# Second router's logits as extra columns of the output product in a bidirectional attention layer

### Which function is being tuned?

```python
# layer 3, on xn = layernorm(x) and ctx
Sim = (xn @ w1)[:, :, None] + (ctx @ w2)[:, None, :] + einsum('bid,bjd->bij', xn * w3, ctx) + b_sim[0]
A = softmax(Sim, axis=2)
hq_hat = einsum('bij,bjd->bid', A, ctx)
Batt = softmax(max(Sim, axis=2), axis=1)
hc_hat = broadcast(einsum('bi,bid->bd', Batt, xn))
feats = concatenate([xn, hq_hat, xn * hq_hat, xn * hc_hat], -1)
x3 = x + tanh(g_xattn[1]) * (feats @ W_qv + b_qv)
# layer 4, on layernorm(x3)
logits = layernorm(x3) @ wg                 # 256 -> 8
probs = softmax(logits); idx = argmax(probs)
locations = cumsum(one_hot(idx), over tokens)   # slots of each expert, capacity 512
...
```

### What does the change do?

The router weights are folded into the other weights: for each of the eight 128-row blocks of `W_qv` the product with `wg_wide` is made once and stored as 8 more columns of `w_f`, and the bias gets 8 as well. `cw` and the folded `w_c` also get 8 columns that add x itself times `wg_wide` (`cw` zeros, `w_c` the weights), so that a tile's output product has 272 columns: 256 outputs, 8 logits of the layer's output, 8 logits of its input. VectorE multiplies the 16 by tanh(g) and the deviation of x and adds them. The scale by the inverse deviation of x3 moves behind the choice of the expert. Each tile now has a PSUM bank of its own, two in turn, and residual and read-out are per tile. The two weight tables are made at the start of the first router, from a transposed `W_qv` that is loaded there, where turns of the identity matrix had been. The products made ahead have 264 columns and are copied out one tile at a time.

```diff
     def on_tensor(pe, table, products_of_weights):
+        table(pe)
         turn_identity(nc, S, ps[7], idle_turns["scores"])
         pe.wait_ge(sc_s, 1)
         for j in range(2):
             ins = nc.tensor.transpose(ps_k[...], score[...], S["ident"][:])
         ins.then_inc(keyT_s, 1)
-        turn_identity(nc, S, ps[7], idle_turns["keys"])
+        products_of_weights(pe)
         pe.wait_ge(bit_s, 4)
...
-            if i == ROUNDS - 2:
-                table(pe)
...
+    def weight_loads(sp):
+        sp.dma_start(wg[:], T["wg"].rearrange("(h p) n -> p h n", p=P)).then_inc(turned_in, 16)
+        for k in range(HALVES):
+            for j in range(2):
+                sp.dma_start(ffn.spare[2 * k + j][:], T["W_qvT"][k * P:(k + 1) * P, 2 * j * D:2 * (j + 1) * D]).then_inc(turned_in, 16)
+        sp.dma_start(S["b_col"][:], T["b_qv"].rearrange("(h p) -> p h", p=P), allow_slow_non_contiguous=True).then_inc(turned_in, 16)
...
     def tables_on_tensor(pe):
-        pe.wait_ge(tab_s, 7)
-        pe.wait_ge(w_s, 64)
+        pe.wait_ge(tab_s, 2)
+        pe.wait_ge(turned_in, 96)
...
+    def weights_on_tensor(pe):
+        pe.wait_ge(mid_s, 2)
+        for i in range(4):
+            for h in range(HALVES):
+                at = (i * HALVES + h) * E
+                for k in range(HALVES):
+                    rows_of_w = ffn.spare[2 * k + i // 2][:, i % 2 * D + h * P:i % 2 * D + (h + 1) * P]
+                    nc.tensor.matmul(ps_ext[:, at:at + E], rows_of_w, wg_wide[:, k, 0:E], start=(k == 0), stop=(k == HALVES - 1))
+        pe.wait_ge(mid_s, 3)
+        at = 4 * HALVES * E
+        for k in range(HALVES):
+            ins = nc.tensor.matmul(ps_ext[:, at:at + E], S["b_many"][:, k, :], wg_wide[:, k, 0:E], start=(k == 0), stop=(k == HALVES - 1))
+        ins.then_inc(mid_ps, 1)
+
+    def weights_on_scalar(act):
+        act.wait_ge(mid_ps, 2)
+        nc.scalar.activation(w_f[:, :, :, D:WIDE], ps_ext[...], ACT.Copy).then_inc(aside.ext_s, 1)
+        nc.scalar.activation(b_qv[:, D:WIDE], ps_ext[:, 4 * HALVES * E:], ACT.Copy).then_inc(aside.ext_s, 1)
...
-        def scaled_logits(u):
-            dve.wait_ge(lg_ps, u + 1)
-            dve.wait_ge(rstd4_s, u + 1)
-            V.tensor_tensor(lgs[:], ps_lg..., rows[:, tiles_of(u), D + 1]..., ALU.mult).then_inc(lgs_s, 1)
+        def logits(u):
+            dve.wait_ge(more_s, QUAD * (u + 1))
+            V.tensor_tensor(lgs[:], more[u % 2][:, :, 0:E], more[u % 2][:, :, E:MORE], ALU.add).then_inc(lgs_s, 1)
...
-        def residual(q, j):
-            dve.wait_ge(out_ps, 2 * q + j + 1)
-            V.scalar_tensor_tensor(rows[:, pair, 0:D], ps_o[j][:]..., S["tanh_g"][:, 1:2], x_in..., ALU.mult, ALU.add).then_inc(x3_s, 1)
-            for t in (2 * j, 2 * j + 1):
-                V.bn_stats(...)
+        def residual(q, t):
+            n = q * QUAD + t
+            dve.wait_ge(out_ps, n + 1)
+            V.scalar_tensor_tensor(rows[:, n, 0:D], ps_o[t % 2][:, 0:D], S["tanh_g"][:, 1:2], x_in[q % 5][:, t, :],
+                                   ALU.mult, ALU.add).then_inc(x3_s, 1)
+            V.tensor_tensor(more[q % 2][:, t, :], ps_o[t % 2][:, D:D + MORE], factor[q % 4][:, t, :], ALU.mult).then_inc(more_s, 1)
+            V.bn_stats(stats4[:, t, :], rows[:, n, 0:D]).then_inc(st4_s, 1)
...
         def out_of_rows(q, t):
+            if n >= 2:
+                pe.wait_ge(more_s, n - 1)
-            M.matmul(here, aT[q % 2][:, t, :], cw[:, q * QUAD + t, :], start=True, stop=False)
+            M.matmul(ps_o[t % 2][:, 0:D + MORE], aT[q % 2][:, t, :], cw[:, n, :], start=True, stop=False)
             for h in range(HALVES):
-                M.matmul(here, ehqT[q % 2][:, h, cols], w_f[:, 2, h, :], start=False, stop=False)
+                M.matmul(ps_o[t % 2][:, 0:WIDE], ehqT[q % 2][:, h, t * P:(t + 1) * P], w_f[:, 2, h, :], start=False, stop=False)
...
-        def turn_result(q):      # eight transposes of x3; two ScalarE copies
-        def logits(u):           # sixteen products of 32 columns; one ScalarE copy
-        def logits_back(u):      # one transpose
```

More of the change, by code:

```diff
@@ L958, in __init__, with tiles_done @@
         self.w_t, self.cT_t = T["W_qv"][D:2 * D].rearrange("(h p) n -> p h n", p=P), T["ctxT"].rearrange("(h p) t -> p h t", p=P)
-        self.cT_in, self.cw_ps, self.cw_s = [sem(f"pa_cT{i}") for i in range(2)], sem("pa_cw_ps"), sem("pa_cw")
-    def pairs_done(self, products):
-        return products // 4
+        self.cT_in, self.cw_ps, self.cw_s, self.ext_s = [sem(f"pa_cT{i}") for i in range(2)], sem("pa_cw_ps"), sem("pa_cw"), sem("pa_w_ext")
+    def tiles_done(self, products):
+        return products // 2
     def load_weights(self, sp):
-        sp.dma_start(self.w_f[:, 1], self.w_t).then_inc(self.room_in[0], 16)
+        sp.dma_start(self.w_f[:, 1, :, 0:D], self.w_t).then_inc(self.room_in[0], 16)
     def load_turned(self, sp, q):
@@ L975, in products_on_tensor @@
             u, h = m // 2, m % 2
-            q, pair = u // QUAD + 2, u // 2
+            q = u // QUAD + 2
+            if m == 0:
+                pe.wait_ge(self.ext_s, 1)
             if m % (2 * QUAD) == 0:
@@ L979, in products_on_tensor, with copy_on_scalar @@
                 pe.wait_ge(self.room_in[group], 16 * self.LOADS[group])
-            if m % 4 == 0 and pair >= 4:
-                pe.wait_ge(self.cw_s, pair - 3)
-            ins = self.nc.tensor.matmul(self.banks[pair % 4][:, u % 2 * D:(u % 2 + 1) * D], self.room[q - 2][:, h, u % QUAD * P:(u % QUAD + 1) * P],
+            if h == 0 and u >= 4:
+                pe.wait_ge(self.cw_s, u - 3)
+            ins = self.nc.tensor.matmul(self.banks[u % 4][:, 0:WIDE], self.room[q - 2][:, h, u % QUAD * P:(u % QUAD + 1) * P],
                                         self.w_f[:, 1, h, :], start=(h == 0), stop=(h == HALVES - 1))
-            if m % 4 == 3:
+            if h == HALVES - 1:
                 ins.then_inc(self.cw_ps, 1)
[L987 to L990, removed]
+    def copy_on_scalar(self, act, u):
+        act.wait_ge(self.cw_ps, u + 1)
+        self.nc.scalar.activation(self.cw[:, 2 * QUAD + u, 0:WIDE], self.banks[u % 4][:, 0:WIDE], ACT.Copy).then_inc(self.cw_s, 1)
 def route_stage(nc, S, T, sem, sb, ps, aside):
@@ L1103, in on_scalar @@
                                      accum_out=count[i % 2][:, 2:3]).then_inc(cnta_s, 1)
-            while copied < aside.pairs_done(aside.FIRST + aside.EACH * i):
+            while copied < aside.tiles_done(aside.FIRST + aside.EACH * i):
                 aside.copy_on_scalar(act, copied)
                 copied += 1
-        while copied < aside.PAIRS:
+        while copied < aside.TILES:
             aside.copy_on_scalar(act, copied)
@@ L1194, in on_vector @@
         first_candidates(0)
+        weights(dve)
         dve.wait_ge(key_s, 1)
@@ L1673, in bidirectional_stage @@
     ehqT = two("ehqT", [P, HALVES, QT])
-    w_c = two("d_w_c", [P, QUAD, HALVES, D])
-    x3T = sb("d_x3T", [P, HALVES, QT])
+    w_c = two("d_w_c", [P, QUAD, HALVES, D + MORE])
+    more, factor = two("d_more", [P, QUAD, MORE]), [sb(f"d_factor{i}", [P, QUAD, MORE]) for i in range(4)]
     rows = S["x1"][:, :, 0:ROW1]
-    lgT, lgs = sb("r_lgT", [P, P]), sb("r_lgs", [P, QUAD, E])
+    lgs = sb("r_lgs", [P, QUAD, E])
+    less = sb("r_less", [P, QUAD, E])
     prob, first = sb("r_prob", [P, QUAD, E]), sb("r_first", [P, QUAD, E])
@@ L1694, in bidirectional_stage @@
      an_s, at_ps, aT_s, top_s, v_ps, vtop_s, vexp_s, vinv_s, batt_ps, batt_s, hc_ps, hrow_s, hcT_ps, hcol_s, wc_s, hq_ps, ehqT_s,
-     out_ps, x3_s, st4_s, mom4_s, rstd4_s, x3_ps, x3T_s, lgT_ps, lgT_s, lg_ps, lgs_s, stored_s) = (sem("pe_" + n) for n in (
+     out_ps, x3_s, st4_s, mom4_s, rstd4_s, more_s, std_s, lgs_s, stored_s) = (sem("pe_" + n) for n in (
         "st", "mom", "ve", "rstd", "shift", "enc", "te_ps", "encT", "encW", "sim_ps", "max", "exp",
         "inv", "an", "at_ps", "aT", "top", "v_ps", "vtop", "vexp", "vinv", "batt_ps", "batt", "hc_ps", "hrow", "hcT_ps", "hcol", "wc",
-        "hq_ps", "ehqT", "out_ps", "x3", "st4", "mom4", "rstd4", "x3_ps", "x3T", "lgT_ps", "lgT", "lg_ps", "lgs",
-        "stored"))
+        "hq_ps", "ehqT", "out_ps", "x3", "st4", "mom4", "rstd4", "more", "std", "lgs", "stored"))
+    turned_in = sem("pe_turned")
     x_half_s, x_half_in = aside.room_in[2], 16 * (aside.LOADS[2] + 1)
@@ L1769, in tables_on_gpsimd @@
         G.memset(wg_wide[:], 0.0).then_inc(tab_s, 1)
+    def tables_on_gpsimd(pool):
+        G = nc.gpsimd
+        G.memset(cw[:, :, WIDE:D + MORE], 0.0)
         G.memset(minus_one[:], 0.0).then_inc(tab_s, 1)
@@ L1814, in on_gpsimd @@
                 send(u, 0, 1)
-                pool.wait_ge(lg_ps, s - 1)
+                pool.wait_ge(batt_ps, s + 1)
                 send(u, 1, QUAD)
-            if is_quad(u) and s > QUADS:
-                send(u, 0, QUAD)
+            if is_quad(s - 2) and s >= QUADS - 1:
+                send(s - 2, 0, QUAD)
             if s == 1:
@@ L1858, in row_max @@
```

(108 more changed lines are left out.)

153 lines of the change are left out of this document (69 added, 84 removed).

### What does the profiler show before the change?

How to read it: one execution, slowest core, us unless ns; L and a number is a source line. 1 busy time by engine, 2 the same in 40 slices (tenths; PEclk the granted TensorE clock), 3 DMA queues, 4 the chain that set the end, 5 groups by cost and what they waited for, 6 DMA issues and landing times.

```text
span 722.9 us, 14924 instructions
## 1 busy us (share of the span) xinstructions
PE 661.1 (91%) x5371; PEld 471.0 (65%) x5371; DVE 422.3 (58%) x1310; ACT 320.2 (44%) x688; POOL 262.3 (36%) x380
## 2 busy tenths in 40 slices
PE   7899998999999988879999999999999999993991
PEld 5465644666666666567656666557878888882881
DVE  6655646788888857873112222112668887774672
ACT  2323334888888853443221212220645555511560
POOL 4201102444444422034465444224101343345475
PEclk9999999999999999989999999999999999997896
DMA  8659832776777129812563994225513473122942
GB/s 255 212 158 219 213 84 63 114 150 141 155 153 159 62 88 199 227 33 60 99 142 45 269 255 95 58 29 104 167 52 121 151 258 115 60 88 71 304 165 77
DMA packets 100849, 98.93 MB, mean 137 GB/s; under 512 B 22007, under 2 KB 91130, under 8 KB 100773
## 3 DMA queue, kind: packets, MB, share of 16 engines
q1 hardware_dynamic: 91560, 81.52, 42.9%
q0 software_dynamic: 9216, 16.46, 10.2%
HBM read 60.15 MB, written 38.05 MB: 136 GB/s over the span
## 4 chain that ended last, share of the span: by engine, by line
PE 50%; DVE 5%; issue 2%; POOL 1%; ACT 1%; DMA 1%; POOLq 0%; DVEq 0%; ACTq 0%
PE pc L1623 10%; PE pc L1600 8%; PE pc L2491 4%; PE pc L2188 4%; PE pc L2181 3%; PE pc L982 2%; PE pc L2226 2%; PE pc L2179 2%; PE pc L1576 2%; PE pc L2148 1%; PE pc L1619 1%; PE pc L61 1%; PE pc L2248 1%; PE pc L2256 1%; PE pc L1588 1%
## 5 line engine op out<-in xcount | busy, mean ns | idle before, releaser
L652 ACT ACTIVATE probs<-pb,b_key_cols 128x512 f32<-128x512 f32 x128 | 91.7, 765 | 6.0 <-PE pb L815 5.8
L1442 POOL DMA_INDIRECT scratch_resid<-y,k_idx x32 | 54.7, 1708 | 82.0 <-DVE y L1508 81.7
L487 DVE TENSOR_REDUCE neg_max<-pb 128x4 f32<-128x512 f32 x128 | 81.2, 675 | 4.1 <-PE pb L795 3.4
L1623 PE MATMUL pc<-w_dn,mid 128*128 128x256 f32 x320 | 73.3, 384 | 0.0
L1551 ACT ACTIVATE mid<-pc,b_up 128x512 f32<-128x512 f32 x35 | 24.0, 687 | 109.7 <-PE pc L1600 109.7
L1623 PEld LDWEIGHTS pc<-w_dn,mid 128*128 128x128 f32 x320 | 59.5, 190 | 12.7 <-issue 5.3
L1600 PE MATMUL pc<-gT,w_up 128*128 128x512 f32 x140 | 61.2, 592 | 0.0
L1508 DVE TENSOR_SCALAR y<-pc,gate 128x256 f32<-128x256 f32 x32 | 15.5, 483 | 65.6 <-PE pc L1623 47.8
L1433 POOL DMA_INDIRECT rows<-scratch_rows,k_idx x32 | 32.0, 999 | 51.1 <-DVE k_idx L1284 39.8
L1600 PEld LDWEIGHTS pc<-gT,w_up 128*128 128x128 f32 x140 | 26.6, 190 | 30.5 <-issue 30.1
L368 POOL CAST nm_parts<-neg_max 128x16 bf16<-128x16 f32 x32 | 6.3, 196 | 100.6 <-DVE neg_max L487 100.6
(11 more groups left out here) (367 smaller groups left out, 1445.6 us busy)
## 6 DMA issues: line engine op xcount, KB each, us to landing
qs<-scratch_qparts SPq DMA_DIRECT2D x48, 128.0 KB, 4.2
ks<-scratch_kparts SPq DMA_DIRECT2D x48, 128.0 KB
w_dn<-in_W_down SPq DMA_DIRECT2D x8, 640.0 KB
scratch_slots<-s_zero SPq DMA_DIRECT2D x1, 4160.0 KB, 19.6
cT<-in_ctxT SPq DMA_DIRECT2D x8, 512.0 KB, 5.9
s_x<-in_x SPq DMA_DIRECT2D x8, 512.0 KB, 6.7
scratch_resid<-s_x SPq DMA_DIRECT2D x16, 256.0 KB, 3.9
scratch_rows<-s_x SPq DMA_DIRECT2D x16, 256.0 KB, 4.7
```

The costliest lines, as they stand in the source:

```text
L487: V.tensor_reduce(neg_max[:, h:h + 4], ps_s[b][:].rearrange("p (h k) -> p h k", h=4), AX.X, ALU.max, negate=True).then_inc(max_s, 1)
L652: A.activation(probs[2 * u + b][:], ps_st[b][:].rearrange("p (h q) -> p h q", h=4), ACT.Exp, bias=key_cols[:, 1, t:t + 1], scale=key_cols[ ...
L1442: pool.indirect_dma_start(out=T["resid"], out_offset=bass.IndirectOffsetOnAxis(ap=S["idx"][:, e, c:c + 1], axis=0), in_=y[e % 2][:, c, :], ...
L1623: ins = nc.tensor.matmul(here(c), mid[e % 2][m][:, c * P:(c + 1) * P], w_dn[e % 2][:, m, :], start=False, stop=(m == MT - 2))
```

### What were the times without the change?

| | before |
|---|---|
| median of 3 runs | 725.29 us |
| profiled execution, its own time | 724.6 us |
| its span | 722.9 us |
| PE / PEld busy | 661.1 / 471.0 us |
| DVE / ACT / POOL busy | 422.3 / 320.2 / 262.3 us |
| mean granted TensorE clock | 0.973 |

### Faster or slower?

New time over old: 1.0269, so slower.

The changed kernel takes 744.58 us (median of 8 runs, 741.81 to 746.75) against 725.11 us before: ratio 1.0269, 95% interval 1.025 to 1.0288, 19.5 us slower.

The account below looks back on a forecast made before the run. The prediction took TensorE to bound the bidirectional stage's steady part, with VectorE limiting the gain. It summed 725.3 - 6 - 3 + 4.6 = 720.9 and forecast 721.0 us, 8 times in 10 between 714.0 and 729.0.

Parts of the forecast that it names:

- the later stages: Stages behind the first router: 6 us gained over the bidirectional steps and 3 us behind the last quad.
- The head: Start of the first router: key turns wait behind six loads, one expected at about 278; 5 us lost.
- less 1 us: Offset to the first router's loss: 1 us gained because tables are no longer made later.
- plus 0.6: Threshold search: 0.6 us lost to wider products and single copies.
- The steps of the bidirectional stage: Up to 1.2 us a step leaves TensorE; VectorE lets 0.75 us through, 6 us in all.
- The two estimates of work in a step: Bidirectional stage: residuals and small products add 1 us a quad on VectorE; 56 extra columns give back 0.2 to 0.4.
- The gain behind the last quad: Behind the last quad the turn, the copy and the logits fall out: 3 us gained.
- The strongest way to the other side: VectorE takes the step's whole gain while late loads leave TensorE idle at the start: 729 us; no own chance given.

### Why was the prediction wrong?

It forecast 721.0 us, a gain of 4 us; the time was 744.58 us, a loss of 19.5 us. The main cause of the loss is the work that was put at the head of the first router. With that head put back to its old order, its weight products and their loads left out, and all later stages kept as changed, the kernel took 724.46 us, as before within the interval (0.9973 to 1.0002). So the later stages, from which 9 us were counted, gave no clear gain. Of these 20.1 us some 5 to 7 belong to a second cause, a pause of GpSimd in the last stage that went with the same edit; the other 13 to 15 are the head's own.

- **The head was mis-sized.** The prediction counted 5 us lost at the start of the first router, less 1 us, plus 0.6. The place was right: the key turns (the two transposes of the scores) do wait for a product that waits for six loads, and the last load landed at 278.8 us, near the 278 that was expected. What was left out is what stands behind it. TensorE took its instructions in the order of the program, so eleven identity turns (2.44 us), meant for the idle time ahead of the key turns, now ran after the wait, and the key turns came at 282.4 instead of 274.1. TensorE had been idle for 9.1 us and ran at half clock, so the table product took 1.00 us and the first two groups of products made ahead 2.93 and 2.50 us instead of 1.44. The 32 weight products took 3.60 us, and 6.63 us in traces where the half clock covered all of them. The first count of the threshold search, which every later stage waits for, came 10.5 us late in this trace. It came 14.0 us late in the trace of the same kernel with twenty-four small fills added to GpSimd's program. Without the weight products, on top of those fills, the kernel took 731.2 us instead of 737.9, and 8.4 us of the 14.0 stayed; they are the wait, the turns and the clock.
- **Turns in the wait did not bring the clock back.** With 56 identity turns ahead of the table product the granted clock was full until 282.8 us and then fell to half; the weight products of 8 columns took 6.63 us, and the first count came no sooner. These turns ended 2.1 us before the last load landed, so a wait filled to its end was not tried; the kernel before, too, lost the clock behind a gap of 2.1 us in TensorE's work. In the changed kernel the clock fell during the idle 9.1 us, rose to full at 283.0 us, with TensorE at work again since 278.9, and fell once more at 286.4 us, with no gap in that work and among the products of 8 columns. The Trainium skill, in "TensorE: Matmul & The Clock Gate", section "What's actually happening", says that the slow clock is the default and that activity releases it. The fall in the wait and the rise at 283.0 us agree with that; the fall at 286.4 us shows an engine that was busy with narrow products and lost the clock all the same.
- **The pause of GpSimd wasn't foreseen at all.** The prediction had no term for it. GpSimd stood still for 6.9 us with its inputs ready, at the start of its 32 scatters of the result, which set the end. With twenty-four small fills added to its program in idle time, and nothing else changed, the kernel took 737.9 us instead of 744.6; the time from the last slot to the first row of the result fell from 15.0 to 9.8 us, and a load on an instruction queue that had stood 2.0 us before that row was gone. What fits is a piece of GpSimd's code that was loaded in a stretch in which transfers of data kept the DMA engines about 90% busy; the shift shows that the place of its program matters, the rest is argued. The Trainium skill, in "Runtime: NRT & Kernel Launch", section "Instruction fetch mechanics", says that an engine fetches its next block over a DMA queue of its own while it works, and that the cost is mostly hidden. If the reading is right, it was not hidden here, 5 to 6 us at one place.
- **The steps of the bidirectional stage gave back almost nothing, and for another reason than the one named.** The prediction took 0.75 us a step from 1.2, because VectorE would be the limit. TensorE's work fell by 1.06 us, the step by 0.09 (17.42 to 17.33 us). The limit is a chain: row maxima, VectorE's statistics, ScalarE's attention weights, its four normalisations of 2.06 us in all, then the exponentials of the row weights, then a turn on TensorE. What was taken from TensorE lay ahead of that turn and had covered the chain; TensorE now waits 0.96 us for it. With 1.0 us of statistics taken from VectorE in each step the step was 17.21 us. With the exponentials ahead of the normalisations it was 16.15 us, on an unchanged 15.02 us of VectorE work, and the time 730.0 us instead of 737.9.
- **The two estimates of work in a step were about right.** The four residuals and four small products on VectorE cost 1.06 us more than the two operations before them, where 1 us was estimated; VectorE's whole work rose by only 0.6 us, from 14.42 to 15.02. The extra columns are 64 on 1,280 of a tile, not 56, and by the mean times of their products cost 0.4 us a step, the upper end of what was counted.
- **The gain behind the last quad was right.** 3 us were counted. From the last row maxima to the last slot it is 38.2 us before and 35.4 after.
- **The strongest way to the other side** named a step without gain and late loads with an idle TensorE, and put them together at 729 us. A step without gain came, but not because VectorE took it. An idle TensorE came too, with the loads about where they were expected. Even so the time was 15.6 us above these 729, by what runs behind the wait and by the pause.

What stays open: 1.9 us of the 2.2 between the end of the search and the first row maxima are the first load of the stage, which landed 4.75 us after its issue instead of 2.86; no run isolates it. The timed runs of the changed kernel lie 1.5 to 6.4 us above its profiled one. The traces with the whole head show two lengths of it, 16.2 us from the stage's first load issue to the first count in two of them and 19.4 to 20.0 in three others. How far the half clock reaches into the weight products makes about 3 us of that. No run has the old head together with ScalarE's new order. An estimate from the two runs, 724.5 us less the 6.5 that the order gave between the first row maxima and the last slot, is 718 us.

### What carries over to other kernels?

Work that prepares a later stage is dear at the head of a chain of small dependent steps: it costs the wait for its loads, everything that stands behind it in the engine's program, and the clock that the idle engine loses. Identity turns meant for an idle gap must stay ahead of the wait. Before crediting work taken from a busy engine, look for what that work was covering: here a 1 us wait for ScalarE stood right behind it, and the order on ScalarE, not the load of any engine, was what had to change. When an engine pauses with all its inputs ready in a stretch of full DMA queues, shift its program by a few harmless instructions: it is a cheap test, and here the pause went.

### What did the runs show of the hardware?

With twenty-four extra instructions on GpSimd the kernel was 6.7 us faster: a pause of GpSimd was gone, and with it an 8 KB load on an instruction queue in a stretch where the DMA engines were about 90% busy. The granted clock of TensorE fell to half at 286.4 us although the engine had been busy without a gap since 278.9 us, up to 282.8 us with the table product and turns of 128 columns and from there with products of 8 columns; it came back at 293.2 us, among products of 264 columns. The head of the first router, with the same instructions, ran in two lengths: 16.2 us in the trace of the changed kernel, 19.4 us in that of the kernel with the fills.
